# Two attention layers on eight cores: layer 1 from one turning matmul per block, raw x as key side, joint value product, another division of the PSUM banks

**Profile.** The page is one execution under the profiler, slowest core; times in us unless marked ns, Lnnn a source line. Parts: engine busy times, 40 slices in busy tenths (PEclk is TensorE's granted clock), DMA queues, the critical chain, the costliest instruction groups (busy, mean ns, idle before and its releaser), DMA issues.

```text
span 68.0 us, 1388 instructions; the slowest of 8 cores (65.3 to 68.0 us)
## 1 busy us (share of the span) xinstructions
PE 63.0 (93%) x529; PEld 48.5 (71%) x529; DVE 37.9 (56%) x92; ACT 31.8 (47%) x72; POOL 5.6 (8%) x12
## 2 busy tenths in 40 slices
PE   0989999999999999999999999999999999999920
PEld 0636778898887786876688776889788778677800
DVE  1032286748797565757146949987907667700330
ACT  0700194300578364288479240544856725967210
POOL 4700396000000000000000000000000000000000
PEclk9999999999999999999999999999999999999999
DMA  0893000000000000000000000000000000110011
GB/s 0 188 167 101 0 0 0 0 0 0 14 0 0 0 0 0 0 0 10 0 0 5 0 0 0 0 10 0 0 0 0 0 0 2 27 19 0 0 19 19
DMA packets 1538, 0.99 MB, mean 15 GB/s; under 512 B 1147, under 2 KB 1403, under 8 KB 1532
## 3 DMA queue, kind: packets, MB, share of 16 engines
q1 hardware_dynamic: 1276, 0.38, 3.4%
q10 hardware_dynamic: 256, 0.53, 3.2%
HBM read 0.78 MB, written 0.13 MB: 13 GB/s over the span
## 4 chain that ended last, share of the span: by engine, by line
PE 88%; DMA 5%; DVE 2%; issue 1%; ACT 0%; DVEq 0%
PE o_ps L418 27%; PE ring_a L378 17%; PE o_ps L335 13%; PE ring_b L401 12%; DMA x_quarters<-x_quarters_in 5%; PE ring_b L368 3%; PE ring_b L392 3%; PE ring_a L442 3%; PE ring_a L359 2%; PE ring_a L447 2%; PE o_ps L341 2%; PE ring_a L346 2%; PE ring_a L353 1%; PE ring_b L431 1%; DVE bn_parts L468 1%
## 5 line engine op out<-in xcount | busy, mean ns | idle before, releaser
L520 DVE TENSOR_REDUCE mx_part<-ring_a 128x2 f32<-128x512 f32 x32 | 21.6, 688 | 8.4 <-PE ring_a L378 8.3
L301 ACT ACTIVATE probs<-ring_b 128x512 f32<-128x512 f32 x32 | 17.7, 597 | 7.2 <-PE ring_b L401 7.2
L418 PE MATMUL o_ps<-probs,val 128*64 128x128 f32 x256 | 19.9, 283 | 0.0
L335 PE MATMUL o_ps<-zeros 128*128 128x256 bf16 x69 | 15.1, 356 | 1.6 <-DVE zeros L465 1.6
L418 PEld LDWEIGHTS o_ps<-probs,val 128*64 128x64 f32 x256 | 13.4, 136 | 3.8 <-issue 0.5
L378 PE MATMUL ring_a<-x_st,g_st 128*128 128x256 f32 x64 | 15.8, 341 | 0.0
L378 PEld LDWEIGHTS ring_a<-x_st,g_st 128*128 128x128 f32 x64 | 10.6, 212 | 2.7 <-issue 1.6
L401 PE MATMUL ring_b<-g_st,x_st 128*128 128x256 f32 x64 | 11.5, 291 | 0.0
L335 PEld LDWEIGHTS o_ps<-zeros 128*128 128x128 bf16 x69 | 7.7, 127 | 4.2 <-issue 1.6
L401 PEld LDWEIGHTS ring_b<-g_st,x_st 128*128 128x128 f32 x64 | 9.0, 190 | 0.7 <-ACT g_st L293 0.2
L273 ACT CAST g_st<-ring_a 128x256 fp32r<-128x256 f32 x8 | 3.0, 374 | 6.4 <-PE ring_a L359 6.3
(11 more groups left out here) (43 smaller groups left out, 35.2 us busy)
## 6 DMA issues: line engine op xcount, KB each, us to landing
x_rep<-x_rep_in ACTq DMA_DIRECT2D x1, 384.0 KB, 5.5
pack_a<-pack_a_in ACTq DMA_DIRECT2D x1, 129.5 KB, 3.3
x_quarters<-x_quarters_in SPq DMA_DIRECT2D x1, 128.0 KB, 3.1
out<-out_sb SPq DMA_DIRECT2D x4, 32.0 KB, 1.6
pack_b<-pack_b_in SPq DMA_DIRECT2D x1, 115.6 KB
```

The source lines that it names most:

```text
L301: nc.scalar.activation(probs[j % NP][:, :], bank_b(s)[:, :], ACT.Exp, scale=SCALE[l])._wait_ge(b_full, in_b(s) + 1).then_inc(b_free, 1)
L335: nc.tensor.matmul(o_ps[0][:, BLOCK:BANK], zeros[:, 0:P], zeros[:, :], start=True, stop=True)
L418: last = nc.tensor.matmul(o_ps[g % NO][q * VW:(q + 1) * VW, 0:BLOCK // 2], val[l][:, kt, :], probs[O_ORDER.index(s) % NP][:, q0:q0 + BLOCK ...
L520: nc.vector.reduce_max(mx_part[l][:, tiles, k:k + 1], bank[:, :].rearrange("p (t k) -> p t k", k=BLOCK), AX)._wait_ge(a_full, in_a(s) + 1) ...
```

**Timings so far.**

| | before |
|---|---|
| time, median of 3 runs | 69.11 us (68.95 to 69.26) |
| profiled execution, its own time | 69.5 us |
| span of the slowest core in it | 68.0 us |
| spans of the 8 cores | 65.3 to 68.0 us |
| TensorE (PE) busy | 63.0 us, 93% |
| VectorE (DVE) busy | 37.9 us, 56% |
| ScalarE (ACT) busy | 31.8 us, 47% |
| GpSimd (POOL) busy | 5.6 us, 8% |

**Task.**

```python
# layer 0
h = group_norm(x, 8 groups) * gamma + beta
q, k, v = h @ wq + bq, h @ wk + bk, h @ wv + bv
y = h + (softmax(q @ k.T / sqrt(32)) @ v) @ wp + bp
# layer 1, q and k of 4 channels only
q, k, v = y @ Wf + bf, y @ Wg + bg, y @ Wh + bh
out = gamma1 * (softmax(q @ k.T) @ v) + y
```

**Patch.** For layer 0 the key side of the scores is now the raw x, split without waiting for the statistics, and the normalisation's scale of the keys goes into `g_st`; G works on the normalised `h` in plain float32. The statistics load carries the scale, offset and a value near the mean, and one matmul on three columns replaces two dependent ones. V computes the values of layer 0 and, for each token, what the token gives by itself to the queries, keys, values and tokens of layer 1. T of layer 0 is no transpose by the identity but one matmul with a weight pack `turn`, so that it yields the projections of layer 1 directly; one VectorE operation per tile adds the token's own part. W, G, V and K of layer 1 are gone, and L, a split into high and low parts, and Y, two transposes of queries and keys, stand between T and the scores of layer 1. M turns a broadcast of the maxima, 128 columns wide, in place of one column. Ring a has four banks, ring b three, and there is one accumulator; the ring of `probs` has eight buffers, and the orders on all engines are new. S and X in layer 1 have 96 rows for S and 128 for X; in layer 0, 98.

```diff
-X_LO = slice(C, 2 * C)
-G_LO = slice(2 * C, 3 * C)
+X_LO = slice(2 * C, 3 * C)
+G_LO = slice(C, 2 * C)
 ONE = STACK
...
+NA, NB, NP, NO = 4, 3, 8, 1
...
+SELF = 0, C
+KEYS = C, C + D1
+KQ = C, C + 2 * D1
+VALUE = C + 2 * D1, 2 * C + 2 * D1
+TOKEN = VALUE[1]
+TURN = TOKEN + 1
+VALUE_COLS = slice(VALUE[0], VALUE[0] + VW)
+VH = VW + TOKEN
+V_TILES = ((0, 1, 2), (3, 4, 5), (6, 7))
...
-    "Z14@0 N0@0 Z3@0 N1@0 W0@0 Z10@0 G0@0 Z1@0 V0@0 G1@0 Z3@0 S2@0 S1@0 Z1@0 V1@0 Z3@0 S0@0 S3@0 Z1@0 S4@0 "
-    "Z2@0 G2@0 Z4@0 M0@0 Z1@0 S5@0 S6@0 "
-    "X0@0 X1@0 S7@0 X2@0 G3@0 O0@0 S8@0 M1@0 X3@0 O2@0 S9@0 X4@0 O1@0 S10@0 X5@0 O3@0 S11@0 X6@0 X7@0 O4@0 S12@0 "
-    "O5@0 T0@0 M2@0 S14@0 O6@0 S13@0 X8@0 X9@0 O7@0 Y0@0 S15@0 X11@0 O8@0 T1@0 X10@0 O9@0 M3@0 "
-    "W0@1 O10@0 X12@0 X13@0 O11@0 Y1@0 G0@1 X14@0 X15@0 T2@0 O12@0 O13@0 S0@1 G1@1 O14@0 V0@1 Y2@0 O15@0 "
-    "S4@1 T3@0 Z2@0 S1@1 Z5@0 Y3@0 Z1@0 S2@1 Z4@0 G2@1 Z1@0 K0@1 Z4@0 S3@1 V1@1 S5@1 G3@1 Z3@0 M0@1 Z6@0 S6@1 "
-    "X0@1 S7@1 X1@1 X2@1 S8@1 O0@1 M1@1 X3@1 O2@1 O1@1 S9@1 X4@1 X5@1 S10@1 O3@1 S11@1 X6@1 X7@1 O4@1 S12@1 O5@1 "
-    "M2@1 S13@1 O6@1 T0@1 S14@1 X8@1 O7@1 S15@1 X10@1 X9@1 X11@1 T1@1 O8@1 M3@1 O9@1 X12@1 X13@1 O10@1 O11@1 "
-    "X14@1 X15@1 O12@1 T2@1 O13@1 O14@1 O15@1 T3@1 "
+    "Z9@0 E0@0 Z6@0 N0@0 W0@0 Z9@0 G0@0 G2@0 G1@0 G3@0 V2@0 S2@0 S1@0 S0@0 Z2@0 S3@0 S4@0 V1@0 V0@0 S7@0 M0@0 S6@0 "
+    "S5@0 S10@0 X0@0 X1@0 S9@0 X2@0 S8@0 X3@0 S11@0 M1@0 O0@0 O1@0 O2@0 O3@0 X4@0 S12@0 X5@0 S14@0 S13@0 M2@0 S15@0 "
+    "X6@0 X7@0 T0@0 X8@0 O4@0 O5@0 O6@0 O7@0 X9@0 X10@0 X11@0 T1@0 Y0@0 O8@0 O9@0 O10@0 O11@0 M3@0 S0@1 Y1@0 T2@0 "
+    "X12@0 X13@0 X14@0 S1@1 S4@1 X15@0 S5@1 O12@0 O13@0 O14@0 O15@0 Y2@0 T3@0 Z2@0 S10@1 S2@1 Z4@0 Y3@0 Z5@0 S3@1 "
+    "S7@1 Z7@0 M0@1 S6@1 S9@1 S8@1 X0@1 X1@1 S11@1 M1@1 S15@1 X2@1 S14@1 X3@1 X4@1 O0@1 O1@1 O2@1 O3@1 X5@1 S13@1 "
+    "M2@1 S12@1 X6@1 X7@1 T0@1 X8@1 O4@1 O5@1 O6@1 O7@1 M3@1 X9@1 X10@1 O8@1 X11@1 T1@1 X12@1 X13@1 O9@1 O10@1 O11@1 "
+    "X14@1 X15@1 T2@1 O12@1 O13@1 O14@1 O15@1 Z3@0 T3@1 "
...
+DVE_ORDER = (
+    "x0@0 x2@0 x1@0 x3@0 G0@0 G2@0 G1@0 G3@0 S2@0 S1@0 S0@0 S3@0 F0@0 S4@0 S7@0 S6@0 S5@0 F1@0 S10@0 S9@0 S8@0 S11@0 "
+    "F2@0 S12@0 S14@0 S13@0 S15@0 T0@0 F3@0 L0@0 T1@0 L1@0 Y0@0 S0@1 Y1@0 T2@0 S1@1 S4@1 S5@1 L2@0 Y2@0 T3@0 L3@0 "
+    "S10@1 S2@1 Y3@0 S3@1 F0@1 S7@1 S6@1 F1@1 S9@1 S8@1 S11@1 S15@1 S14@1 F2@1 S13@1 S12@1 T0@1 F3@1 T1@1 T2@1 T3@1 "
...
+    "c0@1 l2@0 l1@0 l0@0 l3@0 f0@0 "
...
+        gn_ps = ring_b[NB - 1]
+        nat_ps = ring_b[0]
+        avg_ps = ring_a[1]
...
+            sp.dma_start(x_stats[:, :], xq_in).then_inc(xq_loaded, 16)
+            sp.dma_start(x_rep[:, half(0)], x_in[:, half(0)]).then_inc(x_loaded[0], 16)
+            sp.dma_start(x_rep[:, half(1)], x_in[:, half(1)]).then_inc(x_loaded[1], 16)
+            sp.dma_start(pack_c[:, :], c_in).then_inc(c_loaded, 16)
...
+            act.dma_start(members[:, :], e_in).then_inc(e_loaded, 16)
+            act.dma_start(pack_b[:, :], b_in).then_inc(b_loaded, 16)
             nc.scalar.preload_act_table(ACT.Exp)
+            act.dma_start(ident[:, :], id_in).then_inc(id_loaded, 16)
...
+                    nc.scalar.copy(x_st[0:COPIES, half(i)], x_rep[:, half(i)])._wait_ge(
+                        x_loaded[i], 16).then_inc(hi_done, 1)
...
+                    nc.scalar.activation(g_st[:, block_cols(i)], bank_a("G" + s[1:])[0:XROWS, 0:BLOCK], ACT.Copy,
+                                         scale=gn_scale[0:XROWS, :])._wait_ge(
+                        a_full, in_a("G" + s[1:]) + 1).then_inc(hi_done, 1)
...
+                    nc.scalar.copy(k_st[0:GROUP, block_cols(i)], bank_a(f"Y{i}@0")[0:GROUP, 0:BLOCK])._wait_ge(
+                        a_full, in_a(f"Y{i}@0") + 1).then_inc(k_made, 1)
...
+                    nc.tensor.matmul(gn_ps[:, 0:3], avg[:, :], off_row[:, :], start=True, stop=True)._wait_ge(
+                        gn_step, GN_SPREAD).then_inc(gn_mean, 1)
...
+                    nc.tensor.matmul(nat_ps[0:KROWS, 0:XROWS], w("qn")[0:C, :], w("k0")[0:C, :], start=True,
+                                     stop=True)._wait_ge(b_loaded, 16)
+                    nc.tensor.matmul(nat_ps[0:KROWS, XROWS:XROWS + VW], w("v0"), w("p0"), start=True,
+                                     stop=True).then_inc(nat_full, 1)
...
+                    gate(nc.tensor.matmul(bank[0:XROWS, 0:BLOCK], w_nat, h[:, block_cols(i)], start=True, stop=True),
+                         a_free, free_a(s)).then_inc(a_full, 1)
...
+                        last = nc.tensor.matmul(bank[:, place_in_bank * VH:(place_in_bank + 1) * VH], h[:, tile(t)], w_vh,
+                                                start=True, stop=True)
...
+                        queries, keys = q_st[0:ONE, :], k_st[0:ONE, :]
...
-                        last = nc.tensor.transpose(bank[0:1, tile(t)], mx[l][:, q:q + 1], ident)
...
+                        last = nc.tensor.transpose(bank[:, tile(t)],
+                                                   mx[l][:, i, t:t + 1].bitcast(F32).to_broadcast([P, P]), ident[:, :])
...
+                        values = vh[:, kt, 0:VW] if l == 0 else tokens[:, kt, VALUE_COLS]
...
-                elif kind == "K":
-                    bank = bank_b(s)
-                    pe.wait_ge(b_free, bank_again_b(s))
-                    for t in range(KT):
-                        last = nc.tensor.transpose(bank[:, t * C:(t + 1) * C], x_full[l][0:C, tile(t)], ident[0:C, 0:C])
-                        if t == 0:
-                            last._wait_ge(a_free, in_a(f"Y{BLOCKS - 1}@{l - 1}") + 1)
-                    last.then_inc(b_full, 1)
...
+                        turn = nc.tensor.matmul(bank[:, 0:2 * TURN], o_sb[g % NO][:, :], w_c("turn"), start=True,
+                                                stop=True)
...
+                        last = nc.tensor.transpose(bank[:, tile(t)], kq[:, i * BLOCK_TILES + t, :].bitcast(F32),
+                                                   ident[:, :])
...
+            nc.vector.tensor_tensor(off_row[:, 0:1], bn_row[:, 0:1], near, ALU.subtract)._wait_ge(
+                gn_step, GN_ROW).then_inc(gn_step, 1)
+            nc.vector.tensor_scalar(var_eps[:, :], bn_row[:, 1:2], EPS, None, ALU.add).then_inc(var_ready, 1)
+            nc.vector.tensor_tensor(off_row[:, 1:2], near, bn_row[:, 0:1], ALU.subtract).then_inc(var_ready, 1)
             dve.wait_ge(gn_step, GN_OFF)
-            nc.vector.scalar_tensor_tensor(out=spread[:, :], in0=off_mean[:, :], scalar=off_mean[:, 0:1],
-                                           in1=bn_row[:, 1:2], op0=ALU.mult, op1=ALU.add).then_inc(gn_step, 1)
-            dve.wait_ge(gn_mean, 2)
-            nc.vector.tensor_scalar(var_eps[:, :], gn_ps[:, 1:2], -1.0, EPS, ALU.mult, ALU.add).then_inc(var_done, 1)
+            nc.vector.scalar_tensor_tensor(out=off_row[:, 2:3], in0=off_row[:, 0:1], scalar=off_row[:, 0:1],
+                                           in1=var_eps[:, :], op0=ALU.mult, op1=ALU.add)._wait_ge(
+                var_ready, 2).then_inc(gn_step, 1)
+            nc.vector.tensor_scalar(group_var[:, :], gn_ps[:, 0:1], gn_ps[:, 1:2], gn_ps[:, 2:3], ALU.mult,
+                                    ALU.add)._wait_ge(gn_mean, 1).then_inc(var_done, 1)
...
+                    nc.vector.tensor_scalar(h[0:C, block_cols(i)], x_rep[0:C, block_cols(i)], gn_scale[0:C, 0:1],
+                                            gn_shift[0:C, 0:1], ALU.mult, ALU.add)._wait_ge(
+                        x_loaded[i * BLOCK // HALF], 16).then_inc(h_made["dve"], 1)
...
+                    nc.vector.tensor_copy(places(0, GROUP), pairs)._wait_ge(
+                        a_free, in_a("T" + s[1:]) + 1).then_inc(kq_high, 1)
+                    nc.vector.tensor_copy(places(2 * D1, GROUP + D1), pairs).then_inc(kq_split, 1)
+                    nc.vector.tensor_tensor(places(D1, GROUP + 2 * D1), pairs, places(0, GROUP).bitcast(F32),
...
+                    nc.vector.tensor_copy(q_st[0:GROUP, block_cols(i)], bank_a(s)[GROUP:2 * GROUP, 0:BLOCK])._wait_ge(
                         a_full, in_a(s) + 1).then_inc(a_free, 1)
...
+                            out=tokens[:, kt, 0:TOKEN], in0=turned[:, t, 0:TOKEN], scalar=recs[:, t:t + 1],
+                            in1=vh[:, kt, VW:VH], op0=ALU.mult, op1=ALU.add)
...
+                    nc.gpsimd.tensor_tensor(x_st[X_LO, block_cols(i)], x_rep[0:C, block_cols(i)],
+                                            x_st[0:C, block_cols(i)].bitcast(F32), ALU.subtract)._wait_ge(
...
+    for at, weight, bias in ((SELF[0], np.eye(C, dtype=f), np.zeros(C, f)), (KEYS[0], L1_conv_Wg, L1_conv_bg),
+                             (KEYS[1], L1_conv_Wf, L1_conv_bf), (VALUE[0], L1_conv_Wh, L1_conv_bh)):
+        for t in range(BLOCK_TILES):
+            put_c("turn", t * VW, t * TURN + at, weight)
+        put_c("token", 0, at, weight)
+        put_c("token", C, at, line(bias))
+    for t in range(BLOCK_TILES):
+        put_c("turn", t * VW + C, t * TURN + TOKEN, np.ones((1, 1), f))
```

(180 more changed lines are left out.)

494 lines of the change are left out of this document (269 added, 225 removed), and 6 rows, old and new, of the table ACT_ORDER.

**Outcome.** New time over old: 0.953, so faster.

The kernel after takes 65.38 us (median of 4 runs, 65.30 to 65.39), the kernel before 69.03 us in the same comparison: a ratio of 0.953, with a 95% interval of 0.944 to 0.962. That is faster by 3.65 us, just under half of the 7.5 us forecast, and above the range of 58.9 to 64.5 us.

The account below looks back on a forecast made before the run. The prediction took TensorE to bound the kernel, much of its work being filling while chains through VectorE and ScalarE are awaited. It summed 69.1 - 3.5 (start) - 4.5 (middle) + 0.5 (wider M) = 61.6 us, range 58.9 to 64.5.

Parts of the forecast that it names:

- The first M comes about 3.5 us earlier: Start of layer 0: a shorter chain and early G and S let the first maxima turn about 3.5 us earlier.
- The shorter chain: At the start: one statistics round trip through TensorE goes, about 1.2 us; G no longer waits for a split, 1 to 1.5.
- float32 G at 0.8 us more: At the start: float32 matmuls for G cost back some 0.8 us of the gain.
- The steady stretches of S, X and O stay as they are: Steady stretches of S, X and O: claimed unchanged, with no gain or loss counted.
- Between the layers about 2 us less: Last T of layer 0 to first M of layer 1, 5.5 us before: a shorter chain takes about 2 us less.
- the 4.5 us counted for the middle: Between the layers: shorter chain and removed G, V, K and W of layer 1 together save 4.5 us.
- The way to a slower kernel: Eight blocks: O waits for ScalarE's copy and bunched O starves the exps, about 1 us each, about 69.8 us; slower 0.04.
- 4.0 us behind it: Behind the start: 4.5 us counted for the middle, reduced by 0.5 for the wider M.

**Why the prediction was right in its direction and wrong in its size.**

The forecast was 61.6 us; the kernel took 65.38. The change gained more than forecast where TensorE ran at 2.4 GHz, and lost the larger part of it again to the clock at the start: with the matmuls G and V of layer 0 reading 128 padded rows instead of 33, at the price of one memset more and a larger one, the kernel takes 59.08 us. That is the main cause of the measured outcome: about 10 us gained, 6.3 of them given back, most of it because TensorE stayed at 1.2 GHz until 24.5 us where the padded kernel is at 2.4 GHz by 13. By stretches of the slowest core, in us:

| stretch | before | after | after, G and V on 128 rows |
|---|---|---|---|
| start to the first M | 17.6 | 19.7 | 16.1 |
| to the last T of layer 0 | 22.7 | 20.4 | 18.1 |
| to the first M of layer 1 | 5.5 | 4.4 | 4.4 |
| to the end | 22.2 | 19.2 | 19.2 |
| span | 68.0 | 63.7 | 57.7 |

1. "The first M comes about 3.5 us earlier" is the step that failed. The shorter chain came in part: statistics to variance in 2.2 us for 2.7 where 1.2 us less was said, variance to G in 2.7 for 3.1 where 1 to 1.5 less was said, G at 8.79 for 10.03 us. But the first M came 2.1 us later. The prediction read the kernel before as if its clock didn't matter, though its loads of 128 columns take 0.25 us before 17 us and 0.15 after, and priced float32 G at 0.8 us more, a figure that no row stands behind. At the lower clock eight G loads took 2.96 us and twelve V loads 2.77; the four G took 3.10 us (8.79 to 11.89), where one of the kernel before took 0.43 (10.03 to 10.46) at the same clock, so float32 cost 1.4 us; one core that was at 2.4 GHz did the same G loads in 1.54. With the padding the first M came 1.5 us earlier than before, so even with the clock up from 13 us on the 3.5 was 2 us too much: the float32 G still ran at 1.2 GHz, and V, with 136 columns a tile for 64, is longer.

2. The clock rises late with the narrow matmuls, not for want of filling. Putting 17 matmuls on zeros back gave 70.50 us and no rise before 19 us on any core. Cutting G and V to 33 and 32 rows in the kernel before took it from 68.7 to 72.0 us and the rise from between 12.5 and 17.3 us to between 18 and 21. With G alone on 128 rows the kernel took 59.44 us, with V alone 62.15. A part is pauses at the changes of rows and not the clock: 0.7 of the 6.3 us, and about 1.5 of the 3.3 us in the kernel before. No run tells whether the rise came late for the narrow rows themselves or for these pauses among them; padding takes both away. Against the pauses speaks that the padded kernel with its O spread has many of 0.17 us and stays at 2.4 GHz. The Trainium skill, "TensorE: Matmul & The Clock Gate", section "What's actually happening", says that the clock is set by how busy TensorE has been. On the slowest core TensorE's matmuls were busy from 8.8 to 24 us and it stayed at 1.2 GHz, so busy time as the profile counts it did not decide; the measurement stands against that reading. The Trainium skill says on the same page, in the section "LDWEIGHTS (loading the stationary operand)", that a load takes its time by columns and not by rows. The trace agrees about the rows: eight G loads take 2.96 us with 33 rows and 3.06 with 128, both at the lower clock, so padding cost next to nothing there.

3. "The steady stretches of S, X and O stay as they are" was wrong, in the kernel's favour. With the padding they take 18.1 and 19.2 us where they took 22.7 and 22.2. Most of this is an order that the prediction saw and took for a risk: the four O of a block stand together. With the O spread again between S and X the padded kernel took 67.61 us instead of 59.08. Each passage into O, whose loads have 64 columns and not 128, and back costs 0.31 us in both traces, and the change cut the passages from 27 to 9: an estimate of 5.6 us of the 7.6. The Trainium skill, "TensorEngine Tiling (Array Packing)", section "Key Properties", says "Changing tiling mode (not just tile) drains the TensorE"; the trace agrees, if O's loads are such a change of mode, with that 0.31 us and a pause of 0.17 us before the loads behind a group of O.

4. "Between the layers about 2 us less" came to 1.1 us, 4.4 for 5.5 us from the last T to the first M of layer 1. The rest of the 4.5 us counted for the middle, the work of W, G, V and K taken out, lies in the stretches of point 3, and no run here parts it from the order.

5. The way to a slower kernel, one accumulator that makes O wait, didn't come: in the trace after no O waits for ScalarE, and only the T do, 0.4 us in all. (Its sum is off besides: eight blocks at 1 us on 61.6 are 69.6 us, not 69.8.) Giving the second accumulator back at the cost of the fourth bank made the padded kernel slower, 60.93 us for 59.08.

So of the two gains forecast, 3.5 us at the start and 4.0 us behind it, the first was a loss of 2.1 us and the second 6.4 us, both read from the spans. What made the second so large, the four O standing together, the prediction had taken for a risk; so much of that gain is luck.

**What to carry to other kernels.**

Read the pace of a repeated load or matmul through the whole timeline before pricing anything at the start, since the same instruction may cost twice as much there, and ask of each change whether it keeps the clock up, not only whether it keeps TensorE busy. When a change narrows the contraction rows of the first long group of matmuls, try padding them: it took 6.3 us off here for one memset more and a larger one. Measure it: no run here tells the rows from the pauses at their changes. Put matmuls whose loads have 64 columns together, as each switch cost 0.31 us here.

**What the runs showed that was not expected.**

- TensorE, busy from 8.8 us on, stayed at 1.2 GHz until 23.3 to 24.5 us on five cores, with 33-row matmuls for 7.9 us of it; on three cores it had been at 2.4 GHz, fell at about 12 us and came back between 22 and 23. Cores that fell were faster (60.7 to 61.0 us) than those that rose late (63.0 to 63.7). In the kernel before two cores fell as well, at 8 and 12 us, and were back at 14.6 and 15.5 us.
- The granted clock reads 1.00 ahead of a core's first recorded change, even where loads take 0.27 us that later take 0.15; the durations tell the clock there.
- A passage into 64-column matmuls and back costs 0.31 us at 2.4 GHz, more than an S load of 0.23.
- Seventeen more matmuls on zeros, set between the narrow ones, made the kernel 5.1 us longer, 0.30 us for each, and no core was at 2.4 GHz before 19 us.
